# Cross-attention and a routed FFN on one core: first transfers, masks and second projections in another order, and zeros multiplied at the start

## The chip, the core and the metric

The kernel runs on one core of a Trainium2 chip. Its engines are TensorE (PE: matrix multiplies and transposes), VectorE (DVE), ScalarE (ACT), GpSimd (POOL) and SyncE (SP). SP and ACT also issue DMA transfers, each through a queue of its own, in program order; the profile calls the issuing side SPq and ACTq. POOL issues indirect transfers. Engines wait for each other by semaphores. The metric is device microseconds of one execution; lower is better. TensorE's clock has two levels, 1.2 and 2.4 GHz, and the profile has a column for the clock that was granted.

## What is computed

A batch of 64 sequences of 64 tokens with 128 features goes through cross-attention with 16 heads of 8 features, and then through a routed feed-forward layer with 8 experts and a shared one. Cut to the core:

```python
x = x + xattn(ctx_1024, ctx_1024, layernorm(x), mask, Wq, bq, Wk, bk, Wv, bv, Wo, bo)
x = x + ffn(layernorm(x), gate, W1, b1, W2, b2, Ws1, bs1, Ws2, bs2)

# xattn: q from layernorm(x), k and v from ctx
logits = einsum('bqhd,bkhd->bhqk', q, k) / sqrt(8)
logits = where(mask[:, None, None, :], logits, -inf)
out = einsum('bhqk,bkhd->bqhd', softmax(logits), v).reshape(b, sq, 128) @ Wo + bo

# ffn: every expert takes the 512 tokens with its highest probabilities
scores, token_idx = top_k(softmax(x @ gate) by expert, k=512)
routed = scatter_add(scores * (gelu(x[token_idx] @ W1 + b1) @ W2 + b2))
return routed + gelu(x @ Ws1 + bs1) @ Ws2 + bs2
```

## The kernel before

The 4096 tokens are 32 tiles of 128, and two tiles are a unit (four sequences), so there are 16 units, 0 to 15. Attention is a pipeline over units, written by hand once for each engine as body(s), and run by pipeline() from step -2 (FIRST) on. s.on(k) asks whether unit step + k exists, and s.u(k) is its number: in step s, TensorE does transposes and the projections to Q and K of unit s + 2, masks, logits and V of unit s + 1, and the transposes of P and the product with V of unit s - 1. Steps -2 to 3 are written out, a loop runs over the middle, and the rest is written out again. Each engine goes through its own list strictly in order.

The chain of a unit is this. GpSimd normalises X (xhat_1, L474 and L476), for which VectorE has to have the statistics of the tiles (stats_1, L581 and L584) and GpSimd the reciprocal root (spread_1), both by chunks of tiles, XCH. Unit 0's normalised x is made by VectorE (L661). TensorE transposes it and ctx (L935, L937) into psJ, ScalarE copies that out (xcT, L388), TensorE multiplies with Wq and Wk (L950), ScalarE copies out K and Q (KT L416, QT L417), and SP spreads the keys to a block diagonal with four small transfers, keys_spread (Kbd, L279), since each tile of 32 rows holds four heads. TensorE adds the mask to psS as a product of an indicator and mask rows (masks, L811), and the logits on top (L821). VectorE takes the maxima and subtracts them (L601, L607), ScalarE exponentiates (L380), VectorE sums (L615, then a reciprocal L618), GpSimd normalises (L460), TensorE transposes (L833), and so on. V (L994) is multiplied into the same psJ as transposes and projections, and copied out as Vz (L425): psJ is one bank, which all three take in turn.

The mask comes as bytes (mask8), is turned by VectorE to rows of 0 and -1e30 in maskr (tables_1, L568), and SP copies of it the part of each unit to mst (L287), from which masks() reads.

First transfers: SP issues X of tiles 0 and 1, the constants, ctx of unit 1, and the mask in four pieces. ScalarE issues ctx of unit 0, the weights, the biases and the other four chunks of X (L333), loads its table for exponentials with a first activation (L336), and issues kb, ws1 and ws2, which the search and the shared expert need much later. bo2 is a single column, Wo times the bias of V (L941).

After attention come the gate's probabilities, a search for the 512th highest probability of each expert by VectorE and TensorE, beside the shared expert (L869, L880), then lists of tokens, indirect gathers, the experts, and indirect scatters that add into the output.

## Time and profile before

| | us |
|---|---|
| median of three runs (lowest, highest) | 381.79 (377.09, 382.4) |
| the profiled execution | 382.22 |
| its span, first to last instruction | 380.4 |
| busy: PE, DVE, ACT, POOL | 295.5, 210.8, 184.8, 219.0 |

The page cuts the span into 40 slices of 9.5 us; each digit is the busy share of a slice in tenths. Here are the engines, the clock and the DMA:

```profile
PE   1379998899999999886978889895999999691000
...
DVE  2557899999999999993278886980000000000000
ACT  1125876677777777764564444432345445130000
POOL 4515677777777776668211111176477888866661
PEclk9999999999999999999999999988599999896555
```

Slices 0 to 3 are the start, 4 to 17 the attention units, 19 to 25 the search and the lists, 26 to 35 the experts, and the last four only scatters. PEld is the weight load of TensorE. A row of the timeline gives the start, the duration, engine, line, operation, out<-in, and in brackets the idle time of the engine just before it and what ended that. "x4" says that four instructions are merged in a row. An fp32 matmul leaves two records.

### The profile page before, as it was taken

The numbers are of one execution on the slowest core, as the hardware profiler recorded it, in microseconds if no ns is written. First come the engines' busy times: TensorE is split into PE (matmuls) and PEld (weight loads), VectorE is DVE, ScalarE is ACT, GpSimd is POOL, SyncE is SP. The second block draws the span as 40 slices with busy tenths as digits, with TensorE's granted clock in tenths as the row PEclk, the third lists the DMA queues.
The fourth block names the chain that finished last, engine by engine and source line by source line (L and its number), as shares of the span: only waits on it lengthen the run. The fifth ranks groups of instructions, "written<-read, shape, count | busy, mean of one in ns | idle before, by whom it ended". The sixth has DMA issues, their size and how long they took to land.

```text
span 380.4 us, 8388 instructions
## 1 busy us (share of the span) xinstructions
PE 295.5 (78%) x3049; PEld 179.1 (47%) x3049; DVE 210.8 (55%) x598; ACT 184.8 (49%) x311; POOL 219.0 (58%) x215
## 2 busy tenths in 40 slices
PE   1379998899999999886978889895999999691000
PEld 1246766676767777664433334442744444330000
DVE  2557899999999999993278886980000000000000
ACT  1125876677777777764564444432345445130000
POOL 4515677777777776668211111176477888866661
PEclk9999999999999999999999999988599999896555
DMA  8513111122121111111298000002222333233331
GB/s 232 149 30 89 34 34 60 42 66 62 61 69 59 59 59 52 51 43 46 60 332 162 28 28 28 29 0 57 62 59 43 45 49 36 43 28 28 28 28 14
DMA packets 41476, 23.61 MB, mean 62 GB/s; under 512 B 10216, under 2 KB 39528, under 8 KB 41448
## 3 DMA queue, kind: packets, MB, share of 16 engines
q1 hardware_dynamic: 30536, 15.90, 14.7%
q0 software_dynamic: 5632, 4.33, 8.9%
q10 hardware_dynamic: 5280, 3.01, 2.9%
q8 instruction: 17, 0.28, 0.3%
q14 instruction: 11, 0.09, 0.1%
HBM read 12.09 MB, written 6.42 MB: 49 GB/s over the span
## 4 chain that ended last, share of the span: by engine, by line
DVE 26%; PE 24%; POOL 20%; issue 15%; DMA 5%; ACT 5%; ACTq 2%; DVEq 1%; SPq 0%; POOLq 0%
POOL out L550 12%; POOL Pn L527 8%; DVE mx L601 6%; DVE sums L615 6%; PE psS L869 5%; DVE junk L696 4%; DMA out<-yo,idx 3%; PE psO L880 3%; DVE Pn L607 3%; PE psS L821 2%; PE psJ L1042 2%; PE psJ L994 2%; PE psJ L950 2%; ACT PTs L375 2%; ACTq L333 1%
## 5 line engine op out<-in xcount | busy, mean ns | idle before, releaser
L460 POOL TENSOR_TENSOR Pn<-Pn,rsum 128x1024 f32<-128x1024 f32 x32 | 60.8, 1902 | 43.8 <-DVE rsum L618 43.4
L353 ACT ACTIVATE hT<-psS,bias_c 128x512 f32<-128x512 f32 x64 | 46.6, 728 | 67.2 <-PE psS L869 66.9
L550 POOL DMA_INDIRECT out<-yo,idx x32 | 50.0, 1564 | 18.6 <-DMA out<-yo,idx 10.1
L527 POOL DMA_INDIRECT Pn<-gather_table,idx x32 | 36.5, 1142 | 20.6 <-DVE idx L773 11.6
L794 DVE TENSOR_TENSOR yo<-psT,Pn 128x512 f32<-128x512 f32 x8 | 5.5, 692 | 76.8 <-DMA out<-yo,idx 52.1
L615 DVE TENSOR_REDUCE sums<-Pn 128x16 f32<-128x1024 f32 x32 | 38.4, 1199 | 6.5 <-ACT Pn L380 6.5
L601 DVE TENSOR_REDUCE mx<-psS 128x16 f32<-128x1024 f32 x32 | 38.9, 1216 | 5.4 <-PE psS L821 5.4
L607 DVE TENSOR_TENSOR Pn<-psS,mx 128x1024 f32<-128x1024 f32 x32 | 39.2, 1225 | 2.7
L518 POOL TENSOR_TENSOR yo<-yo,X 128x512 f32<-128x512 f32 x8 | 10.1, 1266 | 52.8 <-ACT yo L369 52.7
L833 PE MATMUL psT<-cst,Pn 128*128 128x128 f32 x256 | 37.9, 280 | 3.3 <-POOL Pn L460 1.5
L375 ACT COPY PTs<-psT 128x512 f32<-128x512 f32 x64 | 35.8, 590 | 7.6 <-PE psT L833 7.5
L869 PE MATMUL psS<-xeT,w 128*128 128x512 f32 x64 | 36.8, 659 | 0.3 <-issue 0.3
L380 ACT ACTIVATE Pn<-Pn 128x1024 f32<-128x1024 f32 x32 | 33.9, 1063 | 5.6 <-DVE Pn L607 5.4
L869 PE MATMUL psS<-X2T,ws 128*128 128x512 f32 x64 | 34.9, 631 | 0.0
L833 PEld LDWEIGHTS psT<-cst,Pn 128*128 128x128 f32 x256 | 29.8, 143 | 8.1 <-POOL Pn L460 3.0
L880 PE MATMUL psO<-hT,w 128*128 128x512 f32 x64 | 33.4, 609 | 0.0
L880 PE MATMUL psO<-hT,ws 128*128 128x512 f32 x64 | 33.3, 608 | 0.0
L950 PE MATMUL psJ<-xcT,w_all 128*128 128x256 f32 x64 | 19.8, 438 | 5.9 <-ACT xcT L388 5.9
L821 PE MATMUL psS<-Kbd,QT 32*64 32x256 f32 x512 | 19.7, 419 | 1.7 <-DMA Kbd<-KT 1.7
L994 PE MATMUL psJ<-w_all,xcT 128*64 128x128 f32 x256 | 19.3, 298 | 0.9 <-ACT QT L417 0.9
L696 DVE TENSOR_SCALAR_CACHE_REDUCE junk<-prT,cand 128x256 bf16<-128x256 f32 x45 | 19.2, 476 | 0.6
L846 PE MATMUL psO<-PTs,Vz 128*32 128x64 f32 x1024 | 18.2, 221 | 0.5 <-ACT PTs L375 0.5
(131 smaller groups left out, 468.3 us busy)
## 6 DMA issues: line engine op xcount, KB each, us to landing
Kbd<-KT SPq DMA_DIRECT2D x64, 32.0 KB, 1.8
gather_table<-xh SPq DMA_DIRECT2D x16, 128.0 KB, 1.9
X2T<-x2Ts SPq DMA_DIRECT2D x16, 128.0 KB, 2.1
w<-W SPq DMA_DIRECT2D x1, 2048.0 KB, 9.1
w<-W SPq DMA_DIRECT2D x8, 256.0 KB, 6.7
out<-yo SPq DMA_DIRECT2D x8, 256.0 KB, 2.3
cin<-ctx SPq DMA_DIRECT2D x15, 128.0 KB, 2.3
X<-x ACTq DMA_DIRECT2D x3, 512.0 KB, 8.6
```

What stands on the lines that cost most here:

```text
L353: nc.scalar.activation(hT[:, m], psS[:, m], ACT.Gelu_apprx_tanh, bias=bias_c[:, b:b + 1]).then_inc(q["a_h"], 1)
L375: nc.scalar.copy(PTs[:, pr, 4 * hf:4 * hf + 4, :], psT[:, hf].rearrange("p (a t) -> p a t", a=4)).then_inc(q["a_pt"], 1)
L460: nc.gpsimd.tensor_tensor(pn, pn, rsum[:, pr].unsqueeze(2).to_broadcast([P, H, S]), ALU.mult).then_inc(q["pl_pn"], 1)
L527: pool.indirect_dma_start(out=gx[:, e % NG, i, :], out_offset=None, in_=table[:, :], in_offset=bass.IndirectOffsetOnAxis(ap=idx[:, e, i:i ...
L550: pool.indirect_dma_start(out=out_rows, out_offset=bass.IndirectOffsetOnAxis(ap=idx[:, e, i:i + 1], axis=0), in_=yo[:, e % 2, i, :], in_of ...
L601: nc.vector.tensor_reduce(mx[:, pr].rearrange("p (g j) -> p g j", g=4), scores(pr), AX.X, ALU.max).then_inc(q["v_max"], 1)
L607: nc.vector.tensor_tensor(Pn[:, s.par(0), pr].rearrange("p (g j k) -> p g j k", g=4, k=S), scores(pr), mx[:, pr].rearrange("p (g j) -> p g ...
L615: nc.vector.tensor_reduce(sums[:, pr], Pn[:, s.par(0), pr].rearrange("p (h k) -> p h k", k=S), AX.X, ALU.add).then_inc(q["v_sum"], 1)
L696: ins = nc.vector.tensor_scalar(junk[:, j - 1], prT[:], cand[:, j:j + 1].bitcast(F32), 0.0, ALU.is_ge, ALU.add, accum_out=cnt[:, j:j + 1])
L833: ins = tr(psT[:, hf, P * a:P * a + P], Pn[:, s.par(-1), pr, P * k:P * k + P], ident)
L869: mm(psS[:, m], w, src, start=True, stop=True).then_inc(q["t_h"], 1)
L880: mm(psO[:], w, hT[:, m], start=(m == 0), stop=(m == NM - 1)).then_inc(q["t_yy"], 1)
```

## The change

The edits, all in the start of the pipeline or in the host arrays:

- XCH has six chunks in place of five: tiles 2 to 7 are split in two.
- ScalarE issues only the chunk with tiles 2 and 3. SP issues tiles 4 to 7 and 8 to 15 right behind the mask, 16 to 23 and 24 to 31 at the ends of steps -2 and -1; kb and ws1 at the end of step 2, ws2 of step 3. The second part of the constants moves from step 0 to 1.
- The mask arrives from the host repeated for the four groups, and comes in two transfers of 4 rows with 2048 bytes in place of four with pieces of 64 bytes.
- masks() reads maskr itself for units 0 to 3 (DIRECT = 4), and SP's copies to mst begin with unit 4.
- On TensorE unit 0's masks stand in step -2, behind its projections; unit 0's logits stand behind unit 1's projections.
- TensorE multiplies a tile of zeros (bf16, 128 x 512) into psS, which the masks overwrite later: ten times before the first transposes, twice before the first projections, three times behind them.
- VectorE makes the statistics of tiles 2 and 3 before it turns the mask.
- GpSimd's reciprocal roots are made by the new chunks, at steps -2, -1, 2 and 3.

```diff
--- before.py
+++ after.py
@@ -50,7 +50,8 @@
...
 KG = 48
-XCH = ((0, 2), (2, 8), (8, 16), (16, 24), (24, NT))
+XCH = ((0, 2), (2, 4), (4, 8), (8, 16), (16, 24), (24, NT))
+DIRECT = 4
 
@@ -268,8 +270,14 @@
...
             sp.wait_ge(q["mzero"], 1)
-            for g in range(4):
-                sp.dma_start(mask8[32 * g:32 * g + 2], mask.rearrange("(i b) k -> b i k", b=2)).then_inc(q["m_ld"], 16)
+            for b in range(2):
+                sp.dma_start(mask8[b:P:32], mask[b]).then_inc(q["m_ld"], 16)
+
+            def x_load(k):
+                sp.dma_start(X[:, XCH[k][0]:XCH[k][1], :], x_v[:, XCH[k][0]:XCH[k][1], :]).then_inc(x_ld[k], 16)
+
+            x_load(2)
+            x_load(3)
 
@@ -280,8 +288,8 @@
...
 
-                if s.on(2):
-                    if not s.looped and s.u0 == FIRST:
+                if s.on(2) and (s.looped or s.u0 + 2 >= DIRECT):
+                    if not s.looped and s.u0 + 2 == DIRECT:
                         sp.wait_ge(q["mrow"], 1)
@@ -298,8 +306,15 @@
...
                     keys_spread(s, 2)
-                if not s.looped and s.u0 == 0:
+                if not s.looped and s.u0 < 0:
+                    x_load(s.u0 + 6)
+                if not s.looped and s.u0 == 1:
                     sp.dma_start(cst[:, C_STK:], consts[:, C_STK:]).then_inc(q["ct_ld"], 16)
+                if not s.looped and s.u0 == 2:
+                    sp.dma_start(kb[:], kbits.rearrange("p (s k) -> p s k", k=4)).then_inc(q["kb_ld"], 16)
+                    sp.dma_start(ws1[:], Ws1).then_inc(q["wf_ld"], 16)
+                if not s.looped and s.u0 == 3:
+                    sp.dma_start(ws2[:], Ws2.rearrange("(m p) d -> p m d", p=P)).then_inc(q["wf_ld"], 16)
 
@@ -329,15 +344,10 @@
...
             act.dma_start(bias_c[:], biases).then_inc(q["br_ld"], 16)
-            for k in range(1, len(XCH)):
-                act.dma_start(X[:, XCH[k][0]:XCH[k][1], :], x_v[:, XCH[k][0]:XCH[k][1], :]).then_inc(x_ld[k], 16)
+            act.dma_start(X[:, XCH[1][0]:XCH[1][1], :], x_v[:, XCH[1][0]:XCH[1][1], :]).then_inc(x_ld[1], 16)
 
...
             nc.scalar.activation(held_a[:], mhalf[:, 0:1], ACT.Exp).then_inc(q["act_tab"], 1)
-
-            act.dma_start(kb[:], kbits.rearrange("p (s k) -> p s k", k=4)).then_inc(q["kb_ld"], 16)
-            act.dma_start(ws1[:], Ws1).then_inc(q["wf_ld"], 16)
-            act.dma_start(ws2[:], Ws2.rearrange("(m p) d -> p m d", p=P)).then_inc(q["wf_ld"], 16)
 
@@ -481,7 +491,7 @@
...
                 if not s.looped:
-                    for n, k in ((-1, 2), (2, 3)):
+                    for n, k in ((-2, 2), (-1, 3), (2, 4)):
                         if s.u0 == n:
@@ -504,7 +514,7 @@
...
                 if not s.looped and s.u0 == 3:
-                    spread_1(4)
+                    spread_1(5)
 
@@ -558,13 +568,14 @@
...
         def _(dve):
+            nc.vector.memset(zeros[:], 0.0).then_inc(q["zset"], 1)
             nc.vector.memset(mask8[:], 0).then_inc(q["mzero"], 1)
...
                 nc.vector.tensor_copy(ind[:], cst[:, C_IND:C_IND + P]).then_inc(q["cdve"], 1)
-                dve.wait_ge(q["m_ld"], 64)
+                dve.wait_ge(q["m_ld"], 32)
                 nc.vector.tensor_scalar(maskr[:], mask8[:], 1.0, MASKED, ALU.subtract, ALU.mult).then_inc(q["mrow"], 1)
@@ -645,7 +656,7 @@
...
                 if not s.looped and 0 <= s.u0 < 4:
-                    dve.wait_ge(x_ld[3 + s.u0 // 2], 16)
+                    dve.wait_ge(x_ld[4 + s.u0 // 2], 16)
                     stats_1(16 + 4 * s.u0, 20 + 4 * s.u0)
@@ -659,8 +670,10 @@
...
                 nc.vector.tensor_scalar(xh1[:, 0, t], X[:, t, :], mv1[:, t, 0:1], rs1[:, t:t + 1], ALU.subtract, ALU.mult).then_inc(q["v_xh0"], 1)
+            dve.wait_ge(x_ld[1], 16)
+            stats_1(*XCH[1])
             tables_1()
-            for k in (1, 2):
+            for k in (2, 3):
                 dve.wait_ge(x_ld[k], 16)
@@ -799,15 +812,25 @@
...
 
+            def warm(n):
+
+                for k in range(n):
+                    mm(psS[:, 3, :], zeros[:, 0:P], zeros[:], start=True, stop=True)
+
+            pe.wait_ge(q["zset"], 1)
+            warm(10)
             pe.wait_ge(q["c_ld"], 16)
...
                 wait(pe, "v_sub", 2 * s.u(1))
-                wait(pe, mst_ld[s.par(1)], 16 * (s.half(1) + 1))
+                direct = not s.looped and s.u0 + 1 < DIRECT
+                if not direct:
+                    wait(pe, mst_ld[s.par(1)], 16 * (s.half(1) + 1 - DIRECT // 2))
                 for g in range(4):
-                    m = mst[32 * g:32 * g + 2, s.par(1)].unsqueeze(2).to_broadcast([2, UT, 4, S])
+                    m = maskr[32 * g:32 * g + 2, UT * s.u(1):UT * s.u(1) + UT] if direct else mst[32 * g:32 * g + 2, s.par(1)]
+                    m = m.unsqueeze(2).to_broadcast([2, UT, 4, S])
                     mm(psS[:, g, :], ind[32 * g:32 * g + 2, :], m, start=True, stop=False, tile_position=(32 * g, 0), skip_group_check=True)
@@ -916,10 +939,6 @@
...
             def body(s):
-                if not s.looped and s.u0 == -1:
-                    pe.wait_ge(q["cdve"], 1)
-                    masks(s)
-                    logits(s)
                 if s.on(-1):
@@ -929,6 +948,8 @@
...
                         pe.wait_ge(q["v_xh0"], UT)
+                    if not s.looped and s.u0 == -1:
+                        pe.wait_ge(q["a_q"], 1)
                     wait(pe, "pl_xh1", s.u(2))
@@ -945,10 +966,19 @@
...
                 if s.on(2):
+                    if not s.looped and s.u0 == FIRST:
+                        warm(2)
                     wait(pe, "a_xt", s.u(3))
...
                     ins.then_inc(q["t_qk"], 1)
+                    if not s.looped and s.u0 == FIRST:
+                        warm(3)
+                        pe.wait_ge(q["cdve"], 1)
+                        pe.wait_ge(q["mrow"], 1)
+                        masks(Step(0, -1, False))
+                    if not s.looped and s.u0 == -1:
+                        logits(s)
                 if s.on(-1):
@@ -1111,7 +1141,7 @@
...
     consts, kbits = constants()
-    arrays = {"x": a["x"], "ctx": a["ctx_1024"], "mask": a["mask_BxS2_bf1"].view(np.uint8),
+    arrays = {"x": a["x"], "ctx": a["ctx_1024"], "mask": np.broadcast_to(a["mask_BxS2_bf1"].view(np.uint8).reshape(NT, 2, 1, S).transpose(1, 2, 0, 3), (2, 4, NT, S)).copy(),
               "W1": a["L0_ffn_W1"], "W2": a["L0_ffn_W2"], "Ws1": a["L0_ffn_Ws1"], "Ws2": a["L0_ffn_Ws2"],
...
               "consts": consts, "kbits": kbits}
```

TensorE's list at its start; psJ takes transposes, projections and V, psS masks, zeros and logits. Before:

```order
L935 MATMUL psJ<-cst,xh 128x128 x2
L937 MATMUL psJ<-cst,cin 128x128 x2
L941 MATMUL psO<-bias_c,w_all 128x1
L950 MATMUL psJ<-xcT,w_all 128x256 x2
L811 MATMUL psS<-mst,ind 128x512 x4
L821 MATMUL psS<-Kbd,QT 64x256 x16
L935 MATMUL psJ<-cst,xh 128x128 x2
L937 MATMUL psJ<-cst,cin 128x128 x2
L950 MATMUL psJ<-xcT,w_all 128x256 x2
L994 MATMUL psJ<-w_all,xcT 64x128 x8
L935 MATMUL psJ<-cst,xh 128x128 x2
```

And with the change:

```order
L818 MATMUL psS<-zeros 128x512 x10
L956 MATMUL psJ<-cst,xh 128x128 x2
L958 MATMUL psJ<-cst,cin 128x128 x2
L962 MATMUL psO<-bias_c,w_all 128x1
L818 MATMUL psS<-zeros 128x512 x2
L973 MATMUL psJ<-xcT,w_all 128x256 x2
L818 MATMUL psS<-zeros 128x512 x3
L834 MATMUL psS<-maskr,ind 128x512 x4
L956 MATMUL psJ<-cst,xh 128x128 x2
L958 MATMUL psJ<-cst,cin 128x128 x2
L973 MATMUL psJ<-xcT,w_all 128x256 x2
L844 MATMUL psS<-Kbd,QT 64x256 x16
```

Zeros stand in three places, and unit 1's transposes and projections have gone from behind unit 0's logits to before them; V of unit 0 (L1024) is the next row after the last.

SP's queue at its start, with Kbd of unit 0 as the first of its kind. Before:

```order
L267 DMA X<-x 128x2x128
L268 DMA cst<-consts 128x256
L269 DMA cin<-ctx 128x2x128
L272 DMA mask<-mask 2x32x64 x4
L287 DMA mst<-maskr 128x128
L279 DMA Kbd<-KT 32x256 x4
L287 DMA mst<-maskr 128x128
L290 DMA cin<-ctx 128x2x128
L279 DMA Kbd<-KT 32x256 x4
```

And with the change:

```order
L269 DMA X<-x 128x2x128
L270 DMA cst<-consts 128x256
L271 DMA cin<-ctx 128x2x128
L274 DMA mask<-mask 4x2048 x2
L277 DMA X<-x 128x4x128
L277 DMA X<-x 128x8x128
L287 DMA Kbd<-KT 32x256 x4
L277 DMA X<-x 128x8x128
L298 DMA cin<-ctx 128x2x128
L287 DMA Kbd<-KT 32x256 x4
L277 DMA X<-x 128x8x128
```

The two mst copies are gone, and four X transfers stand in the queue, one of them between unit 0's keys and ctx of unit 2.

## Rows read from the trace of the kernel before

**Rows 1.** The page, part 1: engine, busy us (share), instructions.
```profile
PE 295.5 (78%) x3049; PEld 179.1 (47%) x3049; DVE 210.8 (55%) x598; ACT 184.8 (49%) x311; POOL 219.0 (58%) x215
```

**Rows 2.** Busy time by stretch: five engines, then PEclk, DMA share, GB/s.
```profile
5.00:10.00 5.00, 1.31 (x6) 1.25 (x6) 0.74 (x3) 1.49 (x2) 0.05 (x1) 1.00 1.17 296
20.00:34.00 14.00, 11.04 (x78) 6.48 (x72) 8.44 (x15) 5.33 (x9) 3.34 (x4) 1.00 0.09 27
30.00:36.00 6.00, 6.00 (x57) 3.42 (x56) 5.60 (x14) 2.17 (x5) 4.11 (x3) 1.00 0.14 35
80.00:100.00 20.00, 19.13 (x340) 14.30 (x336) 18.49 (x40) 15.61 (x30) 14.51 (x17) 1.00 0.20 64
166.00:180.00 14.00, 9.65 (x176) 7.03 (x174) 8.08 (x23) 8.31 (x16) 10.03 (x14) 1.00 0.13 40
263.00:277.00 14.00, 13.72 (x213) 8.45 (x211) 0.44 (x2) 5.76 (x5) 7.35 (x8) 0.51 0.24 63
```

**Rows 3.** VectorE's maxima (L601): count, ns min/median/max, first and last start.
```profile
L601 DVE TENSOR_REDUCE mx<-psS x32: 1190/1217/1226, 20.4 to 167.0; 128x16 f32<-128x1024 f32 x32
```

**Rows 4.** Timeline of VectorE, 20 to 46: start, duration, line, operation [idle before, releaser].
```profile
30.30 1.22 DVE L615 TENSOR_REDUCE sums<-Pn 128x16 f32<-128x1024 f32 x1 [5.07 <-ACT Pn L380]
...
34.09 1.19 DVE L601 TENSOR_REDUCE mx<-psS 128x16 f32<-128x1024 f32 x1
...
39.99 1.22 DVE L615 TENSOR_REDUCE sums<-Pn 128x16 f32<-128x1024 f32 x1 [1.06 <-ACT Pn L380]
...
41.91 1.22 DVE L615 TENSOR_REDUCE sums<-Pn 128x16 f32<-128x1024 f32 x1 [0.41 <-ACT Pn L380]
...
44.34 1.19 DVE L601 TENSOR_REDUCE mx<-psS 128x16 f32<-128x1024 f32 x1
```

**Rows 5.** Timeline of ScalarE and its queue (ACTq), 0 to 36.
```profile
2.26 5.35 ACTq L333 DMA_DIRECT2D X<-x  x4
7.64 1.28 ACT L336 ACT_TABLE_LOAD   x1 [7.64 <-issue]
...
11.20 0.58 ACT L388 COPY xcT<-psJ 128x512 f32<-128x512 f32 x1 [2.07 <-issue]
...
13.95 0.47 ACT L416 ACTIVATE KT<-psJ,bias_c 128x256 f32<-128x256 f32 x1 [2.00 <-PE psJ L950]
...
29.21 2.00 ACT L380 ACTIVATE Pn<-Pn 128x1024 f32<-128x1024 f32 x2
```

**Rows 6.** Timeline of TensorE, 5 to 54, in its first stretches.
```profile
6.40 0.63 PE L937 MATMUL psJ<-cst,cin 128*128 128x128 f32 x2
...
18.18 2.02 PE L821 MATMUL psS<-Kbd,QT 32*64 32x256 f32 x32 [1.74 <-DMA Kbd<-KT]
...
24.91 1.98 PE L994 MATMUL psJ<-w_all,xcT 128*64 128x128 f32 x16 [0.93 <-ACT QT L417]
27.57 0.69 PE L935 MATMUL psJ<-cst,xh 128*128 128x128 f32 x2 [0.69 <-ACT Vz L425]
...
29.36 2.07 PE L950 MATMUL psJ<-xcT,w_all 128*128 128x256 f32 x4 [0.67 <-ACT xcT L388]
...
38.65 1.03 PE L950 MATMUL psJ<-xcT,w_all 128*128 128x256 f32 x4
...
51.67 1.09 PE L994 MATMUL psJ<-w_all,xcT 128*64 128x128 f32 x16
```

**Rows 7.** Tile mst, the mask multiplies: ns min/median/max, first and last start.
```profile
L811 PE MATMUL psS<-mst,ind x64: 383/385/604, 15.8 to 161.7; 2*128 2x512 bf16 x64
```

**Rows 8.** Tile X: ns of one DMA issue, min/median/max, first and last start.
```profile
L333 ACTq DMA_DIRECT2D X<-x x4: 457/1278/2247, 2.3 to 5.4; - x4
```

**Rows 9.** Timeline of all engines, SPq and VectorE, 0 to 60.
```profile
10.11 1.23 DVE L568 TENSOR_SCALAR maskr<-mask 128x2048 bf16<-128x2048 uint8 x1 [4.28 <-DMA mask<-mask]
...
14.45 2.39 SPq L279 DMA_DIRECT2D Kbd<-KT  x4
```

**Rows 10.** DMA issues, 0 to 60: engine, count, KB, median us to landing.
```profile
cin<-ctx SPq DMA_DIRECT2D x6, 128.0 KB, 2.4
```

More of the change, by code:

```diff
@@ L105, in build @@
         ones = sb("ones", [P, P], BF16)
+        zeros = sb("zeros", [P, 512], BF16)
         tokh = sb("tokh", [P, E * NT], F16)
@@ L184, in build @@
         psJ = es.enter_context(nc.psum_tensor("psJ", [P, 512], F32))
-        names = """c_ld ct_ld act_tab br_ld w_ld m_ld kb_ld wf_ld x_ld0 x_ld1 x_ld2 x_ld3 x_ld4 ctx_ld0 ctx_ld1 tab_st0 tab_st1
+        names = """c_ld ct_ld act_tab br_ld w_ld m_ld kb_ld wf_ld x_ld0 x_ld1 x_ld2 x_ld3 x_ld4 x_ld5 ctx_ld0 ctx_ld1 tab_st0 tab_st1
             kbd_ld0 kbd_ld1 mst_ld0 mst_ld1 x2_st0 x2_st1
-            bo2_mm bo2_ok cdve cpool mrow mzero
+            bo2_mm bo2_ok cdve cpool mrow mzero zset
             v_st1 v_ag1 v_ve0 v_xh0 pl_ve1 pl_rs1 pl_c1 pl_xh1 v_max v_sub v_sum v_rec a_o pl_pn v_x1 v_st2 v_ag2 pl_ve2 pl_rs2 pl_c2 pl_xh2
```

## The prediction

> **What bounds the kernel now.** I read the page, then busy time by stretch, then the timelines of the first 54 us. TensorE has the most busy time (295.5 us of 380.4), but no engine is full over the span [rows 1]. In 20 us of the attention loop VectorE works 18.5 us and TensorE 19.1, whose gaps the modelled ends hide in part [rows 2]. The last of the 32 maxima starts at 167.0 [rows 3], the second one of unit 1 about 2.4 after 34.09: 130.5 us for 14 units, 9.3 each. One unit follows the other without a gap at VectorE. Whatever brings the first units forward moves all later ones with them, and behind the loop comes a serial chain (search, lists, experts, scatter) that has no start time of its own. So the question is how much earlier VectorE becomes busy.
>
> In the first 34 us it is mostly waiting. It begins unit 0's maxima at 20.4 [rows 3], is idle for 5.07 before its first sums at 30.30, and reaches unit 1 at 34.09. In unit 1 it waits 1.06 and 0.41 more for exponentials, and reaches unit 2 at 44.34 [rows 4].
>
> Three things hold it there:
> - ScalarE. The transposes that its first copy needs end at 6.40 + 0.63 = 7.03 [rows 6], but the copy starts at 11.20, since its queue issues four X transfers (5.35), the table load comes at 7.64, and behind it stand kb and two ws transfers [rows 5].
> - Order. TensorE does unit 0's logits, then unit 1's transposes and projections, then unit 0's V at 24.91, and only then (psJ is free) unit 2's transposes at 27.57 [rows 6]. ScalarE's program has the copy of these ahead of unit 0's exponential, so this starts at 29.21 [rows 5].
> - TensorE's clock. The four projection records take 2.07 at 29.36 and 1.03 at 38.65, V takes 1.98 at 24.91 and 1.09 at 51.67 [rows 6]: 1.2 GHz at first, 2.4 from some point before 38.65 on. The granted clock reads 1.00 in 20 to 34 all the same [rows 2], so at the start the durations must be read, not that column. TensorE was busy 11.0 of these 14 us and stayed at 1.2 GHz [rows 2].
>
> **The change, part by part.** *ScalarE's queue.* Three X transfers, kb, ws1 and ws2 leave it; one X transfer of two tiles stays. Its issue costs 0.46 (the shortest of the four [rows 8]), so the table load (1.28) runs from about 2.8 to 4.1 and the copy is free to start at 7.07: gain 4.13 on that copy.
>
> *Zeros.* The memset of zeros (half of the mask memset's words) is hidden behind X's landing. Ten 512-column bf16 multiplies start at about 1.4. No row shows a series of them. The nearest is the mask multiply, bf16 with 512 columns too: 0.604 at 1.2 GHz and 0.385 at 2.4 [rows 7]. The difference of 0.22 is one column a cycle (512 columns take 0.43 and 0.21), the rest is run-in. So ten take 4.3 if only the columns count and 6.0 if each takes its whole duration; they end at 5.7 to 7.4, against the transposes, which before could start at 5.95: cost 0 to 1.5. I take the low end, because neighbouring matmul records of this trace overlap (the four masks together took no longer than one). Two more stand before the projections, in the 0.6 us in which ScalarE copies: 0 to 0.3. Three more and the masks lie in the time in which keys travel.
>
> *Projections, keys.* With the copy at 7.07 the projections start at about 7.8 (before: 11.20 to 11.84, plus what the two zeros leave over) and end at 8.9 at 2.4 GHz or 9.9 at 1.2. From the K copy to the first logits the old kernel takes 18.18 - 13.95 = 4.23, of it 2.39 the issue of four Kbd transfers [rows 5, 6, 9]. So keys are there at 13.3 or 14.3.
>
> *Masks direct.* Units 0 to 3 read maskr instead of mst; four mst transfers go. VectorE got the mask only at 10.11, after 4.28 of idling [rows 9]; the new transfers have 8 long rows in place of 256 pieces of 64 bytes. Landing lies between about 6.5, when the small X transfer should be there, and the old 10.1. Early: maskr done at 8.9, hidden. Late: maskr at 11.3, and now unit 1's transposes, which stand behind the masks on TensorE, are held, about 1.2 us. I take 0.5.
>
> *Unit 1's projections early.* On TensorE they now stand ahead of unit 0's logits. They wait for unit 1's normalised x from GpSimd, about 10.0 (statistics of two tiles at 7.5, root, two operations of 0.6). From transposes to the end of projections it is 27.57 to 31.43 = 3.86 at 1.2 GHz [rows 6], about 2.7 at 2.4. At 2.4 GHz: 10.2 to 12.9, hidden behind the keys (13.3). At 1.2 GHz TensorE is only through zeros and masks at 12.0, so they end at 15.9 and logits start at 15.9, not 14.3: here the move costs 1.6 in unit 0 and gives it back later.
>
> *VectorE's first sums.* V now follows the logits at once. From V's start to the first sums it is 30.30 - 24.91 = 5.39 at 1.2 GHz [rows 4, 6], about 4.1 at 2.4 (V 0.89 and transposes 0.4 shorter). At 2.4 GHz: logits 13.3 to 14.4, chain until 18.5; but VectorE's own four operations of 1.22 [rows 3] last from 14.5 to 19.4, so the sums start at 19.4: gain 10.9. At 1.2 GHz: logits 15.9 to 17.9, sums at 23.3: gain 7.0. Unit 1's two waits (1.06 + 0.41) are of the kind that 2.4 GHz removes, since transposes, logits and V of unit 1 halve: 1.5 more, or nothing at 1.2.
>
> *SP's queue.* Two X transfers stand behind the mask and ahead of Kbd 0, one between Kbd 0 and ctx of unit 2, one behind Kbd 1; kb, ws1, ws2 follow at steps 2 and 3, after Kbd. Issue is 0.46 to 2.25 each [rows 8]. The first two are through by about 7.5 at worst, before the K copy at 9. The third is issued from 11.9, and its 512 KB take 1.8 us at 296 GB/s [rows 2]; ctx of unit 2 behind it takes 2.4 to land [rows 10], so it is there at about 16, just when unit 2's transposes want it (16.1). I cost it at nothing; the cover is the 0.9 us by which VectorE is later than the chain. The statistics of tiles 16 to 23 come long after.
>
> *Does the clock stay up?* From 166 to 180 TensorE was busy only 9.65 of 14 us [rows 2], and the granted clock stayed at 1.00, in a part of the trace in which that column does show the low level (0.51 from 263 to 277). The new start has gaps of the same size as that stretch. What lifted the clock before 38.65 was work without a gap: 6.00 of 6 us from 30 on [rows 2]. The ten zeros are such work from 1.4 on, and the transposes follow within half a microsecond. So I take 2.4 GHz from unit 0's projections on.
>
> The Trainium skill (TensorE: Matmul & The Clock Gate, Part 1) says that the low clock is the default and that activity lifts it, but its section on HAM oscillation describes a kernel whose waits for data between short bursts bring it down again each time. By the first the sum is the one below; by the second the waits for ScalarE's copies and for the keys would undo the zeros, and it would be that of 1.2 GHz, 375.2. The stretch from 166 to 180 speaks against the second here, the one from 20 to 34 leaves it open.
>
> **Sum.** 10.9 + 1.5 = 12.4, less 0.5 for the mask and 0.2 for the zeros: 11.7. The sum is made against the profiled execution, 382.22 (its span 380.4 and 1.8 around it); the median of the three runs is 381.79, the lowest 377.09. 382.2 - 11.7 = 370.5.
>
> **Rivals.**
> 1. The clock stays low or falls again before unit 1. For it: TensorE was busy 11.0 of 14 us from 20 on and stayed low [rows 2]; the zeros end before the real work begins. Against: the zeros are work without a gap, such as preceded the rise before 38.65. Gain 7.0, so 375.2; a rise midway gives 372 to 375.
> 2. The queue on SP is late: X transfers take 2.25 to issue and hold ctx 2 and Kbd 1. Price 0.5 to 3 beyond the cover, so 373 with the clock high. For it: the third X transfer stands directly ahead of ctx 2. The Trainium skill (DMA: Bandwidth & Descriptors, HWDGE ordering) says that each ring takes its descriptors in order, which is this mechanism; no row of before has an X transfer ahead of ctx on SP.
> 3. The other side, slower: the clock rises early and then falls within the attention loop, because TensorE at 2.4 GHz has gaps. A unit whose multiplies all run at 1.2 GHz would be bound by TensorE: 19.1 of 20 is busy at 2.4 GHz, so a unit of 9.3 would cost up to 8 more. Over about one and a half such units the gain is gone. Against: a late TensorE becomes dense and the clock rises again, as it did before 38.65, and the short durations of 51.67 are those of the loop [rows 6].
> 4. The start is no bound at all (the gain is taken back behind the loop): nothing there waits for a fixed time; the price would be the whole gain, 382.
>
> **Numbers.** Forecast 0.58, low clock 0.25, SP's queue 0.11, slower 0.03, no bound 0.03. The forecast's own range is 367 to 374, from the bounds above (mask up to 1.2, zeros up to 1.8) and from the spread of the runs before, 5.3 us for one kernel; with rivals 1 and 2 it reaches to 377. Two per cent is 7.6 us, about what a measurement of this kernel can tell from no change, so the line is 374.2. Faster by over 2%: the forecast nearly whole, most of rival 2 and the better part-way cases of rival 1, 0.70. Within 2%: 0.27. Slower 0.03.
>
> **What the new profile would show.** ScalarE's first copy at about 7.1. Projections with records of 1.1 in sum by 8 to 12 (at 2.07: rival 1). First logits at 13.3 to 14; V right behind. First sums at about 19.4 and unit 1's maxima at about 23.3 (before 34.09), unit 2's at about 32 (before 44.34), and no waits for exponentials in unit 1. ctx 2 as a releaser of unit 2's transposes would speak for rival 2. The loop's pace must stay 9.3; otherwise the prediction is wrong in its frame. A mask landing after 9 shows in maskr's start.

## The result, and the profile after

The changed kernel takes 370.13 us (median of 4 runs, 369.14 to 371.68) against 381.43 (377.09 to 382.4): ratio 0.973, interval 0.966 to 0.980, so faster. By the ratio that is 10.4 us (7.7 to 13.0), by the medians 11.3. The forecast was 370.5. The profiled execution took 369.97, with a span of 368.2.

The page, part 1, as in [rows 1]:

```profile
PE 297.0 (81%) x3064; PEld 178.3 (48%) x3064; DVE 210.9 (57%) x599; ACT 185.4 (50%) x311; POOL 220.9 (60%) x217
```

Busy times are the old ones to within 2 us; only the span is shorter. So hardly any work went away, waits did. ScalarE and its queue at the start, as in [rows 5]:

```profile
2.27 0.46 ACTq L347 DMA_DIRECT2D X<-x  x1
...
7.08 0.58 ACT L398 COPY xcT<-psJ 128x512 f32<-128x512 f32 x1 [2.83 <-PE psJ L958]
...
17.45 1.06 ACT L390 ACTIVATE Pn<-Pn 128x1024 f32<-128x1024 f32 x1
```

One X transfer is left (0.46 in place of 5.35), and the first copy starts at 7.08 and not at 11.20, with the end of unit 0's transposes as its releaser. The exponential of unit 0 starts at 17.45 (before 29.21). TensorE's timeline, as in [rows 6]:

```profile
1.19 4.45 PE L818 MATMUL psS<-zeros 128*128 128x512 bf16 x10 [1.19 <-DVE zeros L571]
...
6.43 0.55 PE L958 MATMUL psJ<-cst,cin 128*128 128x128 f32 x2
...
7.71 1.13 PE L973 MATMUL psJ<-xcT,w_all 128*128 128x256 f32 x4 [0.16 <-ACT xcT L398]
...
10.43 0.41 PE L956 MATMUL psJ<-cst,xh 128*128 128x128 f32 x2 [0.61 <-issue]
...
11.73 1.13 PE L973 MATMUL psJ<-xcT,w_all 128*128 128x256 f32 x4 [0.67 <-ACT xcT L398]
13.19 1.12 PE L844 MATMUL psS<-Kbd,QT 32*64 32x256 f32 x32 [0.33 <-DMA Kbd<-KT]
14.24 1.09 PE L1024 MATMUL psJ<-w_all,xcT 128*64 128x128 f32 x16
16.31 0.41 PE L956 MATMUL psJ<-cst,xh 128*128 128x128 f32 x2 [0.97 <-DMA cin<-ctx]
```

Ten multiplies of zeros take 4.45 us, about 0.43 each and a run-out at the end. The transposes of ctx take 0.55 (0.63 in [rows 6], 0.38 later), the first projections 1.13: the clock rose within those transposes, before 6.82, where the next row begins. Unit 1's projections stand at 11.73, in the time in which unit 0's keys are spread; the logits start at 13.19, and V right behind. VectorE's timeline, as in [rows 4] and the first row of [rows 9]:

```profile
6.83 1.22 DVE L579 TENSOR_SCALAR maskr<-mask 128x2048 bf16<-128x2048 uint8 x1
...
14.48 1.22 DVE L612 TENSOR_REDUCE mx<-psS 128x16 f32<-128x1024 f32 x1 [3.24 <-PE psS L844]
...
19.27 1.21 DVE L626 TENSOR_REDUCE sums<-Pn 128x16 f32<-128x1024 f32 x1
...
23.05 1.19 DVE L612 TENSOR_REDUCE mx<-psS 128x16 f32<-128x1024 f32 x1
...
27.81 1.21 DVE L626 TENSOR_REDUCE sums<-Pn 128x16 f32<-128x1024 f32 x1
...
31.59 1.19 DVE L612 TENSOR_REDUCE mx<-psS 128x16 f32<-128x1024 f32 x1
```

The mask is there before it is asked for (maskr at 6.83, no idle time ahead of it). VectorE's first maxima start at 14.48 (before 20.36), its first sums at 19.27 (30.30), unit 1's maxima at 23.05 (34.09), unit 2's at 31.59 (44.34), and the sums of unit 1 at 27.81 wait for nothing. From unit 2 on the old pattern runs, only earlier. The first operation of VectorE behind attention is the maximum over the gate's outputs; before and after:

```profile
187.98 0.42 DVE L671 TENSOR_REDUCE mxl<-lg 128x32 f32<-128x256 f32 x1
```

```profile
175.22 0.42 DVE L684 TENSOR_REDUCE mxl<-lg 128x32 f32<-128x256 f32 x1
```

It is 12.76 earlier, as unit 2 is (12.75). Behind it 192.4 us were left before and 193.0 are now, so 0.6 of the gain was given back there and the span is 12.2 shorter.

Of the kernel with the old order, below, two of four executions were disturbed, so that its ratio is from the other two, 371.73 and 376.55, and its profile, of a disturbed one, serves for the order of events and not for what the edit costs.

### The profile page after: what moved, and what is told of

Its sections match the earlier page's. It is cut to its first block, busy times and chain, and to the rows that moved or that the text cites. A ratio compares the mean times of both kernels' runs of the same rounds, so it can differ in the third digit from the quotient of the medians.

```text
span 368.2 us, 8415 instructions
## 1 busy us (share of the span) xinstructions
PE 297.0 (81%) x3064; PEld 178.3 (48%) x3064; DVE 210.9 (57%) x599; ACT 185.4 (50%) x311; POOL 220.9 (60%) x217
## 4 chain that ended last, share of the span: by engine, by line
DVE 31%; PE 24%; POOL 19%; issue 15%; DMA 5%; ACT 3%; DVEq 1%; SPq 0%; ACTq 0%; POOLq 0%
POOL out L560 12%; DVE mx L612 8%; DVE sums L626 7%; PE psS L892 6%; POOL Pn L537 6%; PE psO L903 4%; DVE junk L709 4%; DVE Pn L618 4%; DMA out<-yo,idx 4%; PE psJ L1072 2%; PE psS L844 1%; PE psO L869 1%; ACT PTs L385 1%; DVE cand L720 1%; DVE X L646 1%
## 5 line engine op out<-in xcount | busy, mean ns | idle before, releaser
L528 POOL TENSOR_TENSOR yo<-yo,X 128x512 f32<-128x512 f32 x8 | 10.1, 1264 | 53.7 <-ACT yo L379 53.7
L856 PE MATMUL psT<-cst,Pn 128*128 128x128 f32 x256 | 39.1, 284 | 2.9 <-POOL Pn L470 1.5
L892 PE MATMUL psS<-X2T,ws 128*128 128x512 f32 x64 | 35.9, 647 | 0.0
L844 PE MATMUL psS<-Kbd,QT 32*64 32x256 f32 x512 | 18.7, 402 | 0.3 <-DMA Kbd<-KT 0.3
L973 PE MATMUL psJ<-xcT,w_all 128*128 128x256 f32 x64 | 17.0, 388 | 1.5 <-ACT xcT L398 1.5
L903 PEld LDWEIGHTS psO<-hT,w 128*128 128x128 f32 x64 | 12.0, 196 | 12.8 <-issue 12.3
```

The source lines that it names most:

```text
L856: ins = tr(psT[:, hf, P * a:P * a + P], Pn[:, s.par(-1), pr, P * k:P * k + P], ident)
L892: mm(psS[:, m], w, src, start=True, stop=True).then_inc(q["t_h"], 1)
L903: mm(psO[:], w, hT[:, m], start=(m == 0), stop=(m == NM - 1)).then_inc(q["t_yy"], 1)
```

## The experiments

Each is timed against the kernel before on the same chip, which had 380.5 to 380.7 there. Single executions of one kernel differ by some us, so the profiled one is used for places and durations, and ratios for times. 0.01 of the ratio is 3.8 us, and the interval of the change itself is 0.966 to 0.980: a difference of 2 us between two of these kernels is not clear of noise.

### All zeros out

```diff
-            warm(10)
...
-                    if not s.looped and s.u0 == FIRST:
-                        warm(2)
...
-                        warm(3)
```

> The changed kernel without its fifteen multiplies of zeros; all else stays. My theory: the zeros raised TensorE's clock at about 6.6 us, so without them the first projections take about 2.07 and not 1.13, unit 1's projections end at about 15 to 16, VectorE's first sums start at about 22.5 to 23.3 (19.27 in the changed kernel), and the time is 374 to 376. Rival: the real work raises the clock soon enough by itself, or the clock does not matter since VectorE is the bound: 370 to 371.5.

Measured: 372.44 (371.62 to 373.43), ratio 0.978 (0.973 to 0.982). TensorE's timeline:

```profile
7.82 2.07 PE L970 MATMUL psJ<-xcT,w_all 128*128 128x256 f32 x4 [0.52 <-ACT xcT L398]
...
12.61 2.07 PE L970 MATMUL psJ<-xcT,w_all 128*128 128x256 f32 x4 [0.68 <-ACT xcT L398]
14.62 1.74 PE L843 MATMUL psS<-Kbd,QT 32*64 32x256 f32 x32
```

The first two projections run at 1.2 GHz (2.07 each); the clock rises within the logits (1.74, between 2.01 and 1.12), at about 16. First sums at 21.35, 2.1 later than with zeros. So both were off: the clock does matter for the first units, but the real work, packed closer than in the kernel before, raises it by itself, and in this trace the zeros are worth about 2 us and not 4 to 6. In the times the 2 us are not clear of noise: 0.978 (0.973 to 0.982) against 0.973 and, in a repeat, 0.975.

This execution shows something else. Busy time by stretch, one from the start and two from the loop (PE, PEld, DVE, ACT, POOL, PEclk, DMA share, GB/s):

```profile
10.00:16.00 6.00, 4.94 (x44) 2.76 (x40) 1.82 (x15) 2.19 (x5) 5.52 (x9) 1.00 0.35 107
55.00:60.00 5.00, 3.34 (x81) 2.73 (x78) 4.73 (x6) 3.12 (x6) 3.87 (x6) 1.00 0.26 66
60.00:65.00 5.00, 5.00 (x57) 2.99 (x50) 4.67 (x13) 2.38 (x5) 3.57 (x3) 0.53 0.16 50
```

TensorE was busy only 3.34 of 5 us from 55 to 60, and from 60 to 65 the clock was down (0.53) while TensorE was busy without a gap; it stayed down until about 67. The step between two units' maxima took 11.30 here in place of 9.48 in the changed kernel. This is my third rival in one piece: it exists, it cost 1.8 us, and it ended by itself.

It is not peculiar to this execution. The page's row of the granted clock, in 40 slices, for the changed kernel:

```profile
PEclk9999989999999999989999999785799999896555
```

The changed kernel's own profile has a fall in its sixth slice: the clock reads 0.50 from 48 to 51. It cost nothing there, since VectorE's steps are the same as in the repeat of the change, which has no fall at that place (11.16 and 11.15 for that unit). The kernel with small mask pieces, below, fell from about 59 to 62, and its step took 9.79 in place of 9.48. The profile of the kernel before has no fall between 40 and 160.

### Only the first ten zeros

```diff
-                    if not s.looped and s.u0 == FIRST:
-                        warm(2)
...
-                        warm(3)
```

> The changed kernel with the ten zeros at the start alone, without the two and the three. My theory: the ten did the raising, and the clock holds over the gap of a microsecond before the first projections: 369.5 to 371, first projections still 1.13. Rival: the two or the three are needed to keep it up, and it falls before unit 0's logits: 372 to 376, with logits of 2.0 in place of 1.12.

Measured: 371.85 (371.22 to 374.02), ratio 0.979 (0.973 to 0.984). TensorE's timeline, and busy time by stretch:

```profile
7.70 1.13 PE L971 MATMUL psJ<-xcT,w_all 128*128 128x256 f32 x4 [0.62 <-ACT xcT L398]
...
12.26 2.07 PE L971 MATMUL psJ<-xcT,w_all 128*128 128x256 f32 x4 [0.68 <-ACT xcT L398]
14.27 2.01 PE L844 MATMUL psS<-Kbd,QT 32*64 32x256 f32 x32
```

```profile
10.00:16.00 6.00, 4.83 (x40) 2.76 (x40) 1.36 (x13) 1.42 (x3) 5.52 (x9) 0.52 0.44 131
```

The ten do raise the clock (1.13 at 7.70), but without the other five it is down again at unit 1's transposes, and projections and logits take 2.07 and 2.01. First sums at 21.25, as with no zeros at all. So the rival had the mechanism right, and the time lies between the two (371.85, the rival began at 372): the five between the real steps are needed to hold the clock, and the ten alone bring nothing that can be told from none (371.85 and 372.44, with ranges that overlap).

The column for the granted clock reads 0.52 here, while it read 1.00 in the same stretch of the kernel without zeros, whose projections took the same 2.07. In every trace here it stands at 1.00 until the first rise, also while the ten zeros run at 1.2 GHz, and agrees with the durations from then on.

### Unit 0's logits first again

```diff
             def body(s):
+                if not s.looped and s.u0 == -1:
+                    logits(s)
...
-                    if not s.looped and s.u0 == -1:
-                        logits(s)
```

> The changed kernel with unit 0's logits ahead of unit 1's transposes and projections on TensorE, as before the change. My theory: the order is worth about 3.5 us: V of unit 0 starts at about 18.5 in place of 14.24, VectorE's first sums at about 22.9 in place of 19.27, time 372.5 to 374.5. Rival: the logits wait for the keys anyway, so the order changes nothing, 370 to 371.

Measured: ratio 0.983 (0.974 to 0.992), which is 4 us of the gain by its middle; the interval overlaps that of the change (0.966 to 0.980). TensorE's timeline, then VectorE's:

```profile
13.11 2.01 PE L844 MATMUL psS<-Kbd,QT 32*64 32x256 f32 x32 [3.37 <-DMA Kbd<-KT]
...
16.84 2.08 PE L975 MATMUL psJ<-xcT,w_all 128*128 128x256 f32 x4 [0.68 <-ACT xcT L398]
```

```profile
25.23 1.22 DVE L626 TENSOR_REDUCE sums<-Pn 128x16 f32<-128x1024 f32 x1 [5.06 <-ACT Pn L390]
```

With nothing to do until the keys are there, TensorE stands idle for 3.37 us, and what follows runs at 1.2 GHz. V of unit 0 stands behind unit 1's projections again and starts at 19.85 (14.24 in the changed kernel). First sums at 25.23, 6.0 later, where I expected 3.6 for the order alone. So in this execution the early projections do two things: they take work out of the chain, and they fill the gap in which the clock falls. It is the slowest of the four, and the fastest, 371.73, lies at the upper end of the changed kernel's range. The trace shows the mechanism; that it is worth about 4 us is suggested and not shown, and how much of it is clock is open.

### Masks through mst again

```diff
-DIRECT = 4
+DIRECT = 0
```

> The changed kernel with masks of all units through mst again (DIRECT = 0). My theory: the mask rows are ready at 8.05, a copy lands about 2.3 later, at 10.4, which is when unit 1's transposes start anyway: 370 to 370.8, and the direct masks were worth under 0.5 us. Rival: the copy and its place in SP's queue ahead of the keys cost its whole 2.3 us, 372.5.

Measured: 370.03 (368.73 to 372.63), ratio 0.973 (0.966 to 0.980): nothing lost. TensorE's timeline:

```profile
9.95 0.40 PE L834 MATMUL psS<-mst,ind 2*128 2x512 bf16 x4 [0.66 <-DMA mst<-maskr]
...
11.66 1.43 PE L973 MATMUL psJ<-xcT,w_all 128*128 128x256 f32 x4 [0.68 <-ACT xcT L398]
13.02 2.01 PE L844 MATMUL psS<-Kbd,QT 32*64 32x256 f32 x32
```

The masks wait 0.66 for the copy and are through by 10.36, when the transposes would start in any case. In this execution, with all fifteen zeros, the clock fell again at about 12.4 (1.43 in place of 1.13, then 2.01). Even so the first sums start at 20.00, only 0.7 later. Whether the 0.66 had a part in the fall can't be told from one execution.

### X, kb and the shared weights on ScalarE's queue again

```diff
-            act.dma_start(X[:, XCH[1][0]:XCH[1][1], :], x_v[:, XCH[1][0]:XCH[1][1], :]).then_inc(x_ld[1], 16)
+            for k in range(1, len(XCH)):
+                act.dma_start(X[:, XCH[k][0]:XCH[k][1], :], x_v[:, XCH[k][0]:XCH[k][1], :]).then_inc(x_ld[k], 16)
...
+            act.dma_start(kb[:], kbits.rearrange("p (s k) -> p s k", k=4)).then_inc(q["kb_ld"], 16)
+            act.dma_start(ws1[:], Ws1).then_inc(q["wf_ld"], 16)
+            act.dma_start(ws2[:], Ws2.rearrange("(m p) d -> p m d", p=P)).then_inc(q["wf_ld"], 16)
...
-            x_load(2)
-            x_load(3)
```

> The changed kernel with all X transfers but the first, and kb, ws1 and ws2, issued on ScalarE's queue again. My theory: the first copy starts at about 11.2 to 11.6 in place of 7.08, and TensorE stands idle for about 4 us, so that its clock falls again: time 374 to 379, of it 4.1 for the copy and up to 5.4 for the clock. Rival 1: the clock holds over the idle time: 374 to 375. Rival 2: the queue hardly matters, since keys and masks bound the first logits: 370 to 372.

Measured: 376.8 (median of 10), ratio 0.990 (0.985 to 0.995). The profiled execution, 373.56, was the second fastest. ScalarE, then TensorE, then VectorE:

```profile
2.27 4.57 ACTq L339 DMA_DIRECT2D X<-x  x5
...
10.13 0.59 ACT L394 COPY xcT<-psJ 128x512 f32<-128x512 f32 x1 [1.77 <-issue]
```

```profile
10.77 2.07 PE L969 MATMUL psJ<-xcT,w_all 128*128 128x256 f32 x4 [3.15 <-ACT xcT L394]
```

```profile
18.42 1.23 DVE L608 TENSOR_REDUCE mx<-psS 128x16 f32<-128x1024 f32 x1 [6.79 <-PE psS L840]
...
179.12 0.42 DVE L680 TENSOR_REDUCE mxl<-lg 128x32 f32<-128x256 f32 x1
```

The copy is at 10.13, 3.05 later (I expected over 4); TensorE is idle for 3.15 before the first projections, and these take 2.07 in spite of twelve zeros ahead of them. First maxima and first sums (23.21) come 3.9 later; by the ratio 6.4 us are lost (0.990 for 0.973), and these two intervals do not overlap. With the zeros and the order in place, the old queue takes back more than half of the gain.

The two rows of VectorE bear on the frame of the prediction. From the first maxima to the maximum over the gate's outputs it is 179.12 - 18.42 = 160.70 here and 175.22 - 14.48 = 160.74 in the changed kernel; the repeat of the change, the kernel with ten zeros and the one through mst have 160.67, 160.74 and 160.73. (Where the clock fell in the loop at a cost, without zeros and with small mask pieces, it is 162.73 and 161.09.) The first maxima of the five lie up to 3.9 us apart, and all of that arrives at the end of attention.

### Zeros alone in the kernel before

```diff
+            pe.wait_ge(q["zset"], 1)
+            warm(10)
             pe.wait_ge(q["c_ld"], 16)
...
+                    if not s.looped and s.u0 == FIRST:
+                        warm(2)
                     wait(pe, "a_xt", s.u(3))
```

> The kernel before with twelve zeros alone (ten ahead of the first transposes, two ahead of the first projections). My theory: the clock rises at about 6.6, but TensorE then stands idle until 11.8 for ScalarE's queue and it falls again: 380 to 382.5, the first projections 2.07. Rival: zeros help by themselves: the clock stays up and the time is 375 to 378.

Measured: 382.01 (median of 10), ratio 1.003 (0.999 to 1.008): nothing. TensorE's timeline:

```profile
11.03 1.78 PE L961 MATMUL psJ<-xcT,w_all 128*128 128x256 f32 x4 [3.70 <-ACT xcT L389]
```

The clock is still up when the first projections begin after 3.70 idle, and falls within them (1.78); what follows is at 1.2 GHz until after 30 (unit 1's projections, at 20.82, take 2.07). By the ten executions this is as expected. The profiled one, 379.67, is among the faster of them, and in it unit 2's maxima start at 41.55 against 44.34 in the profile of the kernel before, with no waits for exponentials in unit 1: one profile of each would have made a gain of 2.5 us out of nothing.

### The queue alone in the kernel before

```diff
-            for k in range(1, len(XCH)):
-                act.dma_start(X[:, XCH[k][0]:XCH[k][1], :], x_v[:, XCH[k][0]:XCH[k][1], :]).then_inc(x_ld[k], 16)
+            act.dma_start(X[:, XCH[1][0]:XCH[1][1], :], x_v[:, XCH[1][0]:XCH[1][1], :]).then_inc(x_ld[1], 16)
...
-            act.dma_start(kb[:], kbits.rearrange("p (s k) -> p s k", k=4)).then_inc(q["kb_ld"], 16)
-            act.dma_start(ws1[:], Ws1).then_inc(q["wf_ld"], 16)
-            act.dma_start(ws2[:], Ws2.rearrange("(m p) d -> p m d", p=P)).then_inc(q["wf_ld"], 16)
...
+            x_load(2)
...
+                if not s.looped and s.u0 < 0:
+                    x_load(s.u0 + 5)
```

kb, ws1, ws2 and the second part of the constants go to SP at the steps of the change.

> The kernel before with only the X transfers from the second chunk on, kb, ws1 and ws2 moved from ScalarE's queue to SP's. My theory: the first copy starts at 7.1, but the old small mask pieces, the mst copy behind them and unit 0's masks ahead of the logits hold the first logits at about 15 to 17, and the clock is low: 1.5 to 4.1 us gained, 377.5 to 380. Rival: the queue alone carries most of the gain: 373 or less.

Measured: 377.36 (374.97 to 378.99, 8 runs) against 380.67, ratio 0.994 (0.991 to 0.997). The profiled execution was the fastest. TensorE, then VectorE:

```profile
14.58 2.01 PE L828 MATMUL psS<-Kbd,QT 32*64 32x256 f32 x32 [1.91 <-DMA Kbd<-KT]
...
18.31 1.13 PE L957 MATMUL psJ<-xcT,w_all 128*128 128x256 f32 x4 [0.68 <-ACT xcT L395]
```

```profile
24.42 1.22 DVE L622 TENSOR_REDUCE sums<-Pn 128x16 f32<-128x1024 f32 x1 [2.79 <-ACT Pn L387]
```

The copy at 7.36 brings the logits to 14.58, 3.6 earlier, and here the clock rose before 18.31, which the kernel before reached only before 38.65. So the queue alone brings 2 to 3 us (2.3 by the ratio, 3.3 by the medians), within what I expected, and not most of the gain. Its trace, the best of eight, has more of it than the others.

### The mask in small pieces again

```diff
-            for b in range(2):
-                sp.dma_start(mask8[b:P:32], mask[b]).then_inc(q["m_ld"], 16)
+            for g in range(4):
+                sp.dma_start(mask8[32 * g:32 * g + 2], mask.rearrange("(i b) k -> b i k", b=2)).then_inc(q["m_ld"], 16)
```

> The changed kernel with the mask in four transfers of 64-byte pieces, as before the change. My theory: it lands at about 9 to 10 in place of under 6.8, maskr is done at about 11, unit 1's transposes start a microsecond later and with them the first logits: 370.8 to 371.8. Rival: with fewer X bytes in the way the pieces land by 7.5 too: 370 to 370.5.

Measured: 369.82 (369.35 to 369.87), ratio 0.972 (0.967 to 0.977). VectorE's timeline:

```profile
7.12 1.22 DVE L579 TENSOR_SCALAR maskr<-mask 128x2048 bf16<-128x2048 uint8 x1
```

maskr starts at 7.12, right behind the cast ahead of it and with no wait for the mask. The rival was right. In these traces it takes two things to make the mask late: small pieces, and X on the other queue beside them. Both together gave 10.11 before, 9.41 in the kernel before with zeros, and 8.83 in the kernel with the queue alone, where ScalarE's queue still had a chunk of six tiles; the pieces without that X are there by 7.12, and the long rows beside all of X on the other queue (the changed kernel with the old queue) by 7.18. For the mask, either edit would have done.

### Early statistics, late tables, more zeros, and the change once more

VectorE is idle for 3.24 before its first maxima, and then has no wait of over 0.4 us until the last units. What can be moved out of steps 0 to 3 should be gained whole.

```diff
             x_load(3)
+            x_load(4)
...
-            for k in (2, 3):
+            for k in (2, 3, 4):
                 dve.wait_ge(x_ld[k], 16)
...
-                if not s.looped and 0 <= s.u0 < 4:
+                if not s.looped and 2 <= s.u0 < 4:
```

For the late tables also:

```diff
-                if not s.looped and s.u0 == 3:
+                if not s.looped and s.u0 == NU + 1:
                     tables_2()
```

And for more zeros, on top of both, warm(1) behind unit 0's masks, warm(2) behind unit 1's transposes and warm(1) behind its projections, into the unused psT.

> The changed kernel itself once more, as the measure for the three beside it. 369.5 to 371.5. If its trace shows TensorE at 1.2 GHz in unit 0's logits, as the one with masks through mst did, then the clock's fall at about 12 us belongs to single executions and not to that edit.

> The changed kernel with the transfer of X's tiles 16 to 23 issued right behind tiles 8 to 15, and their statistics made before VectorE's first maxima, where it is idle for 3.24 us, in place of steps 0 and 1. If VectorE is the bound from its first maxima on, each of the two statistics of 1.2 us that leaves the steps is gained whole: 367.3 to 368.5, unit 2's maxima at about 29.2. Rival: the transfer lands late or holds the keys, and the first maxima move by as much: 370 or more.

> As the one with early statistics, and the four casts and the memset of the search's tables (1.5 us in step 3) moved to VectorE's idle time behind the last unit. Theory: 1.5 us more, 366 to 367. Rival: they delay the gate's probabilities there and give it back, 368.

> As the one with late tables, and four more multiplies of zeros in TensorE's remaining gaps ahead of unit 0's logits: one behind the masks, two behind unit 1's transposes, one behind its projections. Theory: they hold the clock at 2.4 GHz until the logits in every execution, so the spread shrinks and the median falls by 0 to 1 us: 365.5 to 366.5. Rival: the clock falls in the same executions all the same, or the zeros delay the logits: 366 to 367.5.

| | median (lowest, highest) | ratio to before (interval) |
|---|---|---|
| the change again | 369.82 (369.55, 373.75) | 0.975 (0.967, 0.983) |
| early statistics | 368.41 (367.35, 369.46) | 0.969 (0.963, 0.975) |
| and late tables | 367.63 (366.21, 368.65) | 0.966 (0.960, 0.973) |
| and more zeros | 366.74 (366.08, 367.57) | 0.964 (0.959, 0.970) |

VectorE with early statistics, then with late tables, then the same cast in the changed kernel with GpSimd's product beside it:

```profile
9.88 1.64 DVE L593 BATCH_NORM_STATS2 st<-X 128x6 f32<-128x128 f32 x8 [0.85 <-DMA X<-x]
...
14.07 1.23 DVE L613 TENSOR_REDUCE mx<-psS 128x16 f32<-128x1024 f32 x1
...
21.64 1.16 DVE L613 TENSOR_REDUCE mx<-psS 128x16 f32<-128x1024 f32 x1
...
29.24 1.16 DVE L613 TENSOR_REDUCE mx<-psS 128x16 f32<-128x1024 f32 x1
```

```profile
165.73 0.20 DVE L585 CAST same<-cst 128x128 bf16<-128x128 f32 x1
```

```profile
49.92 1.90 POOL L470 TENSOR_TENSOR Pn<-Pn,rsum 128x1024 f32<-128x1024 f32 x1
...
50.76 1.14 DVE L584 CAST same<-cst 128x128 bf16<-128x128 f32 x1
```

Tiles 16 to 23 are done by 14.07, the maxima did not have to wait, and the steps from unit 0 to 1 and from 1 to 2 are 7.57 and 7.60 in place of 8.57 and 8.54: 2.0 us out of the steps, of which the median shows 1.4.

The tables bring 0.8 more by the medians, between my 1.5 and the rival's nothing, and less than the spread. The traces say more: from the first maxima to the end of attention it is 157.4 with late tables (and again with more zeros) and 158.7 without, so 1.4 of the 1.5 was gained there, but in this execution the first maxima started 0.5 later (14.56 and 14.07). The cast that took 1.14 in step 3 takes 0.20 where it stands now. In step 3 it ran beside GpSimd's product, which ended at 51.82, and the cast ended at 51.90; in nine traces of this study the cast ends 0.08 or 0.09 behind that product. Behind attention GpSimd was idle for the 2.87 before 165.89. So most of the 1.14 looks like time in which the cast stood until GpSimd was through; no run moved the one away from the other alone.

With four more zeros TensorE's logits take 1.12, but so they do in the traces of the two kernels without them, and the four runs lie within 1.5 us against 2.4: no proof that the four zeros do anything. The median, 366.74, is a little above what I expected and within the rival's range. The last version is 3.1 us below the change by the medians, and its median is the lowest of this study.

In the change once more the logits, at 13.42, take 1.12 too. So neither trace of the change, nor that with small mask pieces, nor the three of the versions above has the fall that the one through mst showed at 12.4. Whether it belongs to that edit or to that execution stays open.

## Why the prediction was right

By its steps:

- *ScalarE's queue.* Copy at 7.08, forecast 7.07. The queue alone in the kernel before moved the first logits by 3.6.
- *Zeros.* 4.45 us for ten, next to the low end of 4.3 that was taken; they end at 5.64 and delay nothing. The clock was up for the first projections, as taken. What the step had wrong is who keeps it up: the ten alone do not. My stretch from 166 to 180 was a poor witness, since it shows a clock that held over gaps in later work, and the start has other gaps.
- *Projections, keys.* Projections at 7.71 (7.8), logits at 13.19 (13.3).
- *Masks.* I took off 0.5 for a late mask. It was there at 6.8, so the term is 0. That direct masks bring nothing that shows, the run through mst says.
- *Unit 1's projections.* 10.43 to 12.86, forecast 10.2 to 12.9. What the order alone is worth (I expected 3.5) is not shown, see above.
- *First sums.* 19.27, forecast 19.4: gain 11.0 for 10.9. The two waits of unit 1 are gone; unit 2 gained 1.7 more for 1.5.
- *SP's queue.* Unit 2's transposes were released by ctx at 16.31, where I had 16.1, and VectorE's cover hid it. Rival 2 was as near as it looked and cost nothing; in the repeat the same transposes waited for ScalarE's copy of V and not for ctx. My remark that no row of before has X ahead of ctx on SP was wrong: X of tiles 0 and 1 stands there ahead of ctx of unit 1.
- *Behind attention.* I had the gain carried whole; 0.6 of 12.76 was given back. Which stage has it was not tried, and single executions differ there by more (191.6 to 193.1 in the profiled ones of all kernels).

The sum was 11.7; the profiled executions differ by 12.25, the medians by 11.3, the ratio makes it 10.4. The mechanism is the one that was forecast, and the 0.4 us between 370.5 and 370.13 owes something to luck. 0.7 was taken off for mask and zeros, which cost nothing, and 0.6 that the forecast had not taken off was lost behind attention. The sum was also made from a profiled execution of 382.22, near the upper end of its kernel's 377.09 to 382.4.

Unproven among the parts are the ones that no run took out alone: the six chunks, GpSimd's roots that follow them, and the statistics of tiles 2 and 3 ahead of the mask.

Of the rivals, the first (low clock) was mis-sized: it gave 375.2, and the kernel without zeros took 372.44. The term that was off is the first sums at 1.2 GHz, 23.3: they came at 21.35. The clock did not stay low until then but rose at about 16, and without zeros ahead of them unit 1's projections ended at 14.7, where the term had 15.9 with the zeros in the way. The 375.2 also lacks the 0.7 that the forecast itself takes off for mask and zeros. The third (a fall in the loop) had 0.03 and came true in single executions at a fraction of its price: 1.8 us at most, against up to 8 for a unit. The Trainium skill (TensorE: Matmul & The Clock Gate, Part 1) has the low clock as the default that activity lifts, and its section on HAM oscillation a fall whenever short bursts wait for data. This case shows both: 2.07 before the first rise, and 1.13, then 2.07 again in the kernel with only ten zeros, behind a gap of 1.34. Not each such gap does it: in the repeat of the change one of 1.59 stands at the same place, and the projections behind it take 1.13.

The parts do not add up. Alone in the kernel before, the queue brings 0.6% and the zeros nothing. Out of the whole, the missing zeros cost 0.5% (0.978 for 0.973), the old order 1.0% and the old queue 1.7%: 1.9, 3.9 and 6.4 us of 381, of which only the last is clear of noise. Queue and order may need each other: with either of them old there is a gap of over 3 us in TensorE's start, and in the three profiles with such a gap after zeros (3.15, 3.37 and 3.70) the clock was low behind it or fell at once.

## What to carry to other kernels

Where one engine is the bound from some point on, as VectorE is here from its first maxima, look at when it first becomes busy, and at what it does from there that could be done in its idle time before: here 12.75 us at unit 2 arrived as 12.2 at the end. Transfers that are not needed soon don't belong on the queue of an engine that has compute to do soon: ScalarE's first copy came at 7.08 in place of 11.20. Multiplies of zeros ahead of the first work did nothing by themselves here (371.85 and 372.44), and five more in the gaps held the clock up; filling a gap with work that has to be done anyway, as with unit 1's projections, also takes that work out of the chain. And time from the first busy row of the bound engine to its last is a finer measure than the whole: it repeated within 0.1 us in five traces whose kernels' median times lie 7 apart.

## What the runs showed that I had not expected

- The column for the granted clock reads 1.00 until the first rise, also where projections take 2.07; after a rise and a fall it reads 0.52 in the same work.
- In single executions the clock fell in the middle of the attention loop: without zeros from 60 to 67, at 1.8 us of VectorE's pace; with small mask pieces from about 59 to 62, at 0.3; in the changed kernel from 48 to 51, at nothing.
- The 64-byte pieces of the mask land by 7.12 when the other queue is nearly empty and at 8.8 to 10.1 with more of X on it (10.11 and 9.41 beside 1.9 MB), while long rows were there by 7.18 beside the same X.
- A cast of 128x128 on VectorE took 1.14 beside GpSimd's product, ending 0.08 behind it, and 0.20 where GpSimd was idle.
